# Energies on four column tiles with x stationary, turned by VectorE, and attention moved in four DMAs a unit

**Profiler page.** The page is one execution under the profiler, slowest core; times in us unless marked ns, Lnnn a source line. Parts: engine busy times, 40 slices in busy tenths (PEclk is TensorE's granted clock), DMA queues, the critical chain, the costliest instruction groups (busy, mean ns, idle before and its releaser), DMA issues.

```text
span 499.0 us, 18714 instructions; the slowest of 8 cores (490.9 to 499.0 us)
## 1 busy us (share of the span) xinstructions
PE 452.3 (91%) x7560; PEld 313.4 (63%) x7560; DVE 309.9 (62%) x648; ACT 341.6 (68%) x609; POOL 285.1 (57%) x428
## 2 busy tenths in 40 slices
PE   1699789999999999999999999999999999998875
PEld 1275557776667677666677666676776666765452
DVE  7423545776766766766677676776677666555432
ACT  1356727877787888777787778777877777883211
POOL 6414645666666666666666666666666666555600
PEclk9959959999999999999999999999999999999889
DMA  8970014577888887787887788888887765566673
GB/s 227 325 275 3 12 34 125 155 250 269 270 271 264 253 277 235 242 257 237 255 247 245 261 274 272 268 262 267 241 266 262 235 216 161 170 176 214 189 258 156
DMA packets 40164, 110.73 MB, mean 222 GB/s; under 512 B 7184, under 2 KB 7184, under 8 KB 40080
## 3 DMA queue, kind: packets, MB, share of 16 engines
q1 hardware_dynamic: 39936, 109.08, 69.5%
q10 hardware_dynamic: 144, 0.47, 0.3%
HBM read 63.39 MB, written 29.36 MB: 186 GB/s over the span
## 4 chain that ended last, share of the span: by engine, by line
POOL 39%; PE 26%; issue 21%; DVE 7%; SPq 1%; ACT 1%; POOLq 1%; DMA 0%; DVEq 0%
PE ps_m L660 11%; POOL att L326 10%; POOL cg L318 6%; POOL gscale L303 6%; POOL t L344 5%; PE ps_h L676 4%; DVE cent L520 3%; PE ps_e L694 3%; PE ps_m L652 3%; PE ps_z L633 2%; POOL rden_s L322 2%; POOL t L348 2%; PE ps_m L653 2%; PE ps_o L682 2%; POOL nw L337 1%
## 5 line engine op out<-in xcount | busy, mean ns | idle before, releaser
L386 ACT ACTIVATE hbd<-ps_h,h_bias,gscale 64x896 f32<-64x896 f32 x128 | 140.0, 1094 | 63.2 <-PE ps_h L676 61.5
L694 PEld LDWEIGHTS ps_e<-xt,hbd 128*60 128x60 f32 x4096 | 122.1, 139 | 22.8 <-ACT hbd L386 16.3
L694 PE MATMUL ps_e<-xt,hbd 128*60 128x28 f32 x4096 | 129.1, 220 | 0.0
L676 PE MATMUL ps_h<-xt,a_wts 64*64 64x448 f32 x512 | 117.2, 577 | 4.2 <-ACT a_wts L403 2.7
L682 PE MATMUL ps_o<-zt,v_wts 64*64 64x448 f32 x512 | 112.2, 555 | 6.8 <-DVE res L553 6.8
L633 PE MATMUL ps_z<-att_bd,xs 128*64 128x112 f32 x2048 | 112.8, 263 | 3.0 <-DMA att_bd<-att_t 2.8
L553 DVE SCALAR_TENSOR_TENSOR res<-ps_o,o_bias,xt 128x896 f32<-128x896 f32 x64 | 73.4, 1147 | 54.5 <-PE ps_o L682 51.4
L633 PEld LDWEIGHTS ps_z<-att_bd,xs 128*64 128x64 f32 x2048 | 100.4, 139 | 8.8 <-issue 4.4
L318 POOL TENSOR_TENSOR cg<-cent,g_all 128x448 f32<-128x448 f32 x32 | 36.6, 1144 | 95.1 <-DVE cent L520 95.1
L395 ACT ACTIVATE zt<-ps_z 128x896 f32<-128x896 f32 x64 | 58.7, 917 | 32.8 <-PE ps_z L633 32.8
L472 DVE BATCH_NORM_STATS2 stats<-xt 128x6 f32<-128x448 f32 x128 | 77.8, 616 | 1.2 <-DMA xt<-in_x_t 1.2
(11 more groups left out here) (59 smaller groups left out, 502.7 us busy)
## 6 DMA issues: line engine op xcount, KB each, us to landing
xs<-in_x_rows SPq DMA_DIRECT2D x64, 512.0 KB, 5.9
xt<-in_x_t SPq DMA_DIRECT2D x64, 448.0 KB, 7.2
out_t<-res SPq DMA_DIRECT2D x64, 448.0 KB, 5.2
att_bd<-att_t SPq DMA_DIRECT2D x256, 64.0 KB, 2.8
const<-in_consts ACTq DMA_DIRECT2D x1, 463.0 KB, 6.8
```

What stands on the lines that cost most here:

```text
L386: nc.scalar.activation(hbd[batch(b), q % 2, :, b, 0:ROWS].rearrange("p (y h) w -> p y h w", y=SIDES), ps_h[batch(b), :, 0:HALF].rearrange( ...
L676: h = nc.tensor.matmul(ps_h[batch(b), j, 0:HALF], a_wts[batch(b), q % W_SLOTS], columns(q, HALF * j, HALF)[batch(b)], start=True, stop=True)
L694: e = nc.tensor.matmul(ps_e[FOUR * c:FOUR * c + TALL, m * ROWS:(m + 1) * ROWS], hbd[:, q % 2, 2 * g + j].rearrange("p b w -> p (b w)")[:, ...
```

**Timings so far.**

| | before |
|---|---|
| median of 3 runs | 503.44 us (502.37 to 505.19) |
| profiled execution, its own time | 500.82 us |
| span of its slowest core | 499.0 us (cores 490.9 to 499.0) |
| TensorE matmuls busy | 452.3 us, 91% |
| ScalarE busy | 341.6 us, 68% |
| VectorE busy | 309.9 us, 62% |
| GpSimd busy | 285.1 us, 57% |
| granted TensorE clock, 100 to 400 us | full speed |
| share of the DMA engines, 100 to 400 us | 0.80 to 0.84 |
| chain that ended last, by engine | GpSimd 39%, TensorE 26%, issue 21%, VectorE 7% |

**Task.**

```python
q, k, v = (einsum('bcqd,ed->bcqe', gn(x), W) + b  for (Wq,bq), (Wk,bk), (Wv,bv))
energy  = einsum('bcqd,bckd->bcqk', q, k)
energy1 = einsum('al,bclv->bcav', w_c, energy)           # 14 x 14 mixing of the rows
energy1 = (energy1 - mean) * rsqrt(var + 1e-5) * ln_g + ln_b   # over the last axis
att     = softmax(energy1 / 8, axis=-1)
out     = x + einsum('bcal,bclv->bcav', att, v)
```

**Modification.**

`energies` swaps its operands: 28 columns of `x` are stationary and the 64 columns of a block-diagonal H are moving, on four column tiles of 32 instead of two of 64. The energies thus come out transposed in blocks of 32 x 32, and a VectorE transposition writes `en` in place of ScalarE's copy. It stands first in VectorE's step. `att_t` then has the layout of `att_bd`, and attention goes in four DMAs a unit, of 128 KB each, instead of eight of 64 KB.

```diff
--- before.py
+++ after.py
@@ -13,6 +13,7 @@
 P = 128
 
 QUAD = 32
+QUADS = 4
 PAIR = 2
 SETS = 2
 SIDES = 2
@@ -102,7 +104,7 @@
         h_bias = sb("h_bias", [P, B_SLOTS])
         o_bias = sb("o_bias", [P, B_SLOTS])
 
-        en = sb("en", [P, 2, 2, UNIT, BLOCKS, PAIR, SEQ])
+        en = sb("en", [P, 2, UNIT, N, QUAD])
         esum = sb("esum", [P, NB])
         cent = sb("cent", [P, NB, SEQ])
         cg = sb("cg", [P, NB, SEQ])
@@ -122,8 +124,8 @@
         rden = sb("rden", [P, NB])
         rden_s = sb("rden_s", [P, NB, PAIR])
         att = sb("att", [P, NB, QUAD])
-        att_t = sb("att_t", [P, 2, 2, UNIT, BLOCKS, QUAD])
-        att_bd = sb("att_bd", [P, BD_SLOTS, SETS, 4, UNIT, BLOCKS, QUAD])
+        att_t = sb("att_t", [P, 2, NB, QUAD])
+        att_bd = sb("att_bd", [P, BD_SLOTS, QUADS, UNIT, BLOCKS, SETS, QUAD])
 
         ps_h = psum("ps_h", [P, SIDES, 512])
         ps_z = psum("ps_z", [P, 2, 512])
@@ -194,7 +196,7 @@
         DMA = 16
         CLEARED = 9
         WEIGHTS = 3 + SETS
-        MOVES = 2 * SETS * 2
+        MOVES = QUADS
 
         block = ctx.enter_context(nc.Block())
 
@@ -249,13 +251,10 @@
                 k = u % BD_SLOTS
                 sp.wait_ge(att_t_ready, u + 1)
                 after(sp, z_mm, UNIT * (u - BD_SLOTS + 1))
-                for c in range(2):
-                    for b in range(SETS):
-                        for j in range(2):
-                            rows, to = FOUR * c + QUAD * b, FOUR * c + QUAD * j
-                            sp.dma_start(att_bd[to:to + QUAD, k, b, 2 * c + j].rearrange("p u i w -> p (u i w)"),
-                                         att_t[rows:rows + QUAD, u % 2, j].rearrange("p u i w -> p (u i w)")
-                                         ).then_inc(att_moved[k], DMA)
+                for t in range(QUADS):
+                    rows = slice(QUAD * t, QUAD * (t + 1))
+                    sp.dma_start(att_bd[rows, k, t].rearrange("p u m b w -> p (u m b w)"),
+                                 att_t[rows, u % 2].rearrange("p n w -> p (n w)")).then_inc(att_moved[k], DMA)
 
             for q in range(X_SLOTS):
                 load(q)
@@ -370,13 +369,6 @@
             nc.scalar.preload_act_table_set("natural_log_exp_and_others")
             act.wait_ge(cleared, CLEARED)
 
-            def energies_out(q):
-                act.wait_ge(e_mm, q + 1)
-                after(act, mix_mm, (q // UNIT - 2) + 1)
-                nc.scalar.activation(en[:, q // UNIT % 2, :, q % UNIT].rearrange("p j i s k -> p j i (s k)"),
-                                     ps_e[:, 0:HALF].rearrange("p (j i w) -> p j i w", j=2, w=ROWS),
-                                     ACT.Copy).then_inc(en_ready, 1)
-
             def h_out(q):
                 k = q % B_SLOTS
                 act.wait_ge(h_mm, SETS * (q + 1))
@@ -439,8 +431,6 @@
 
             for q in STEPS:
                 u = q // UNIT - 1
-                if has(q - 1):
-                    energies_out(q - 1)
                 if q % UNIT == 1 and unit(u):
                     first_rsqrt(u)
                 if has(q - Z_LAG):
@@ -509,6 +499,12 @@
                 nc.vector.tensor_scalar(o_bias[:, k:k + GN_PAIRS], o_sums, part["bv"], None,
                                         ALU.add).then_inc(o_bias_ready, 1)
 
+            def turn_energies(q):
+                dve.wait_ge(e_mm, q + 1)
+                after(dve, mix_mm, (q // UNIT - 2) + 1)
+                nc.vector.transpose(en[:, q // UNIT % 2, q % UNIT].rearrange("p n w -> p (n w)"),
+                                    ps_e[:]).then_inc(en_ready, 1)
+
             def row_sums(u):
                 dve.wait_ge(mix_mm, u + 1)
                 nc.vector.reduce_sum(esum[:], mixed, AX_X).then_inc(esum_ready, 1)
@@ -543,7 +539,7 @@
                 dve.wait_ge(att_ready, u + 1)
                 if unit(u - 2):
                     dve.wait_ge(att_moved[u % BD_SLOTS], moves(u - 2))
-                nc.vector.transpose(att_t[:, u % 2].rearrange("p j u i c -> p (j u i c)"),
+                nc.vector.transpose(att_t[:, u % 2].rearrange("p n c -> p (n c)"),
                                     att[:].rearrange("p n c -> p (n c)")).then_inc(att_t_ready, 1)
 
             def result(q):
@@ -572,6 +568,8 @@
                 even = q % UNIT == 0
                 if q == -4:
                     product_of_weights()
+                if has(q - 1):
+                    turn_energies(q - 1)
                 if even and unit(u - 1):
                     maxima(u - 1)
                 if not even and unit(u - 1):
@@ -632,7 +630,7 @@
                     for b in range(SETS):
                         z = nc.tensor.matmul(ps_z[other(b), i // (BLOCKS // 2), at:at + 2 * DATA],
                                              xs[:, q % XS_SLOTS, b, i],
-                                             att_bd[:, u % BD_SLOTS, b, :, q % UNIT, i, 0:ROWS],
+                                             att_bd[:, u % BD_SLOTS, :, q % UNIT, i, b, 0:ROWS],
                                              start=True, stop=True)
                 z.then_inc(z_mm, 1)
 
@@ -658,7 +656,7 @@
                 after(pe, cent_ready, u)
                 for s in range(PAIR):
                     m = nc.tensor.matmul(mixed, part[f"mix{s}"],
-                                         en[:, u % 2, :, :, :, s].rearrange("p j u i k -> p (j u i) k"),
+                                         en[:, u % 2, :, :, SEQ * s:SEQ * (s + 1)].rearrange("p j n k -> p (j n) k"),
                                          start=s == 0, stop=s == PAIR - 1)
                 m.then_inc(mix_mm, 1)
 
@@ -687,13 +685,13 @@
             def energies(q):
                 pe.wait_ge(hbd_ready, SETS * (q + 1))
                 after(pe, en_ready, q)
-                for j in range(2):
-                    for i in range(BLOCKS):
-                        for c in range(2):
-                            g, m = 2 * i + c, BLOCKS * j + i
-                            e = nc.tensor.matmul(ps_e[FOUR * c:FOUR * c + TALL, m * ROWS:(m + 1) * ROWS],
-                                                 hbd[:, q % 2, 2 * g + j].rearrange("p b w -> p (b w)")[:, 0:TALL],
-                                                 columns(q, g * DATA + j * ROWS, ROWS), start=True, stop=True)
+                for m in range(BLOCKS):
+                    for t in range(QUADS):
+                        slot = QUADS * m + t
+                        e = nc.tensor.matmul(ps_e[QUAD * t:QUAD * t + ROWS, m * FOUR:(m + 1) * FOUR],
+                                             columns(q, slot * ROWS, ROWS),
+                                             hbd[:, q % 2, slot].rearrange("p b w -> p (b w)"),
+                                             start=True, stop=True)
                 e.then_inc(e_mm, 1)
 
             for q in STEPS:
```

**Forecast.** The prediction took a loop through GpSimd and VectorE, not TensorE, as the bound, at 13.4 us per two-step unit. The odd step's transposition adds 0.6 us x 32 units, 19 us, giving 521 us, range 508 to 531.

**Outcome.** New time over old: 1.0418, so slower.

The changed kernel took 523.16 us (median of 4 runs, 522.32 to 527.3) against 502.9 us of the kernel before on the same chip: ratio 1.0418, 95% interval 1.0345 to 1.049. It is 20 us slower, near the 521 us that were predicted.

The account below looks back on a forecast made before the run.

Parts of the forecast that it names:

- the odd step's transposition: VectorE, right ahead of den: predicted to run at once and push den, rden, rden_s and att by about 0.6 us.
- The size of the transposition: VectorE: 1024 columns take 1237 ns, so one of 512 columns was predicted to take about 0.62 us.
- The even step's transposition: VectorE, even step: predicted to land where VectorE idles ahead of tmax and cost nothing.
- The energies: TensorE batch outside the loop: estimated at 1.3 to 2.0 us a step against 1.95.
- 492 us if TensorE were the bound: Strongest opposing case: TensorE is the bound, energies fall to 1.3 us, VectorE's waits swallow the turn; about 492 us.
- over 530 us if the four tiles did not overlap: TensorE energies: if the four column tiles don't overlap, the kernel was predicted to go over 530 us.
- a saving on TensorE would only lengthen its wait: TensorE energies: a saving only lengthens its wait; a loss up to 0.5 us a step would hide there.
- The forecast loop: Loop through GpSimd and VectorE, from gshift to the next gshift: predicted to set the 13.4 us period per two-step unit.

**Why the prediction was right.**

**What sets the period.** The prediction took the loop gshift, mixing, centring, square sums, softmax sums, reciprocals, att, Newton steps, gshift as the limit, and not TensorE, though TensorE was busy 48 of every 50 us. That held. The change took 0.85 us of energies out of each step (1.95 to 1.10 us), and TensorE's wait for gshift, which GpSimd makes and the mixing stands behind, grew from 0.47 to 1.64 us a unit. With the odd step's transposition of the energies behind the reciprocals and all else of the change kept, the units at the full clock took 13.43 us, as before the change, and the kernel took 501.98 us against 504.97 us of the kernel before (ratio 0.9956, interval 0.9918 to 0.9993): TensorE's saving does not shorten a unit.

**The main cause.** In the odd step the VectorE transposition of the energies stands between the square sums (ssum) and the softmax sums (den), and VectorE takes its instructions in the order of its program; everything behind it on the loop came 0.6 us later. The unit's period went from 13.44 to 14.03 us, GpSimd's wait for the reciprocals from 1.43 to 2.03 us. Two runs show it from both sides: with it moved behind the reciprocals, the loss is gone; with a transposition of the same size that nobody reads added to the old kernel, first in every step, the time rises by 3.58% (3.4 to 3.76), 18 us where the whole change cost 21. The Trainium skill, PSUM — Partial Sum Buffer, section Engine vs sequencer instructions, says of VectorE's queue that it is strictly first in, first out. The trace agrees, since den started 1.17 us after ssum with its data long there (the exponentials had ended by 267.4 us, den started at 271.05).

**The size of the transposition.** It was estimated at 0.62 us, as half of a transposition of 1024 columns, and took 0.70 us. What counts on the loop is the distance to the next start, 0.63 us (271.05 - 270.42), and the unit grew by 0.59 us. The prediction took 0.6 us times 32 units, 19 us; the old kernel with the unread transposition in every step lost 18.0 us.

**The even step's transposition.** It was to fall where VectorE idles ahead of the maxima (tmax) and cost nothing. That was right: the old kernel with the unread transposition in even steps alone took 1.001 (0.9964 to 1.0055) of its time.

**The energies.** The estimate was 1.3 to 2.0 us a step, and 1.10 us was measured: this term was mis-sized. Four tiles instead of two, with 64 moving columns instead of 28, made a batch 1.95/1.10 = 1.8 times as fast. The Trainium skill, TensorEngine Tiling (Array Packing), section Theoretical Speedup, allows up to four times the speed where a small dimension is at most 32 and up to two times where it is at most 64. The step between the two, a factor of two, is near the 1.8 measured here. The error did not enter the sum, as the batch stands outside the loop. The prediction's two other times, 492 us if TensorE were the bound and over 530 us if the four tiles did not overlap, were given without a sum; neither condition held, as a batch of 1.10 us shortened no unit and the tiles did overlap.

**The step that was missing, and the luck.** The prediction said that a saving on TensorE would only lengthen its wait. Two other things came with it. They can be read on the slowest core of each profile, where `rden_s` (the scaled reciprocals on GpSimd) marks the units:

| us | before | after | more |
|---|---|---|---|
| up to the first `rden_s` | 56.6 | 53.2 | -3.4 |
| the first 26 periods, each at 13.44 or 14.03 | 349.4 | 364.8 | 15.4 |
| what single ones of these were longer | 3.2 | 14.6 | 11.4 |
| the last 5 periods | 62.1 | 63.5 | 1.4 |
| after the last `rden_s` | 27.7 | 24.7 | -3.0 |
| span | 499.0 | 520.8 | 21.8 |

The forecast loop accounts for 15.4 and 1.4 us of the 21.8. The 11.4 us come mainly from the lower clock. Between 100 and 400 us the granted clock was full (2.4 GHz) throughout in the kernel before; after the change it fell to half (1.2 GHz) now and then. Of the 12 long periods of the changed kernel 11 hold a mixing, which is part of the loop, at the lower clock (2.11 to 3.33 us instead of 1.75), and in 8 of these the period is longer by just what the mixing is, to 0.01 us: 15.48 against 14.03 us where the mixing took 3.21 us.

Start and end were 6.4 us shorter; on the end all cores agree (27.4 to 28.4 us before, 24.4 to 25.2 after), while the start varies by 8 us between the cores of the kernel before. The kernel with the transposition behind the reciprocals has both as well, 14.4 us of longer units and an end of 24.7 us, so that in it they nearly cancel. The forecast was thus right in its mechanism and nearly right in that term; that the total came within 2 us of 521 is in part luck, as the prediction had neither the 11 us nor the 6 us.

The lower clock came with long standstills of TensorE. In the changed kernel all 54 falls on its eight cores between 100 and 450 us came during or within 2 us after one of 1.46 to 2.41 us; with the unread transposition in the old kernel TensorE never stood longer than 1.07 us there, and no core's clock fell. An exception, one of 33 falls with the transposition behind the reciprocals, began 2.4 us after a standstill of only 0.87 us, so the length alone does not decide. One wide matmul more a unit, laid into the wait, shortened the wait to 1.5 us at most and made the falls fewer, 31 instead of 54, but the time stayed at 522.71 us. No run took the falls away from the changed kernel, so what it would take without them is not shown.

**What to carry to other kernels.**

Ask of work that moves to another engine not how busy that engine is, but what stands behind it in the engine's order: of two equal VectorE instructions, 0.7 us each, one cost 18 us over the kernel and the other nothing, at a VectorE load of 65 to 67%. The place can be read ahead of time: follow the chain of waits once around the period, and look for the gap between neighbours on it (here the square sums and the softmax sums, none) against the idle time elsewhere (1.20 us ahead of the maxima). TensorE was 96% busy here and not the bound: it waited once a period for the same semaphore, and 0.85 us less work a step shortened no period. Nor is work taken from such an engine free of effect: it stood still longer, and in part of the units its clock was lower afterwards.

**What the runs showed that was not expected.**

TensorE seems to run out of instructions. In the changed kernel some batches of small matmuls stop in the middle with nothing to wait for. Between 150 and 350 us its slowest core shows 4.3 us of waits for nothing that the profile shows (1.9, 1.0, 0.8 and 0.6), the old kernel 1.1 us, and the old one with the unread transposition none. One stop on the timeline of the changed kernel:

```profile
99.48 0.85 PE L691 MATMUL ps_e<-hbd,xt 128*28 128x64 f32 x43
102.36 0.53 PE L691 MATMUL ps_e<-hbd,xt 128*28 128x64 f32 x21 [2.02 <-issue]
102.82 3.25 PE L631 MATMUL ps_z<-att_bd,xs 128*64 128x112 f32 x32
```

The same in short stretches: TensorE's busy time, granted clock, DMA share and GB/s:

```profile
101.00:102.00 1.00, 0.00 (x0) 1.00 0.98 386
...
103.00:104.00 1.00, 1.00 (x14) 0.50 0.75 215
```

The batch breaks after 43 of 64 matmuls for 2.02 us, while the DMA engines are full (share 0.98), and the clock falls to half right behind it: the attended batch takes 3.25 us instead of 1.75. Counted by the records of TensorE, the stops stand at the same places on several cores (behind 1,091, 1,341 and 1,590 matmuls of the span), about 250 apart or a half of that; 125 matmuls with a weight load each are 250 instructions, and a packet of the instruction queue has 16 KB. The changed kernel with six of its eight groups of energies issued twice (112 matmuls in 1.77 us) fetched 84 such packets instead of 60 for 6144 more instructions, 256 to a packet; its stops reached 2.9 us and it took 555.73 us, though each batch was still shorter than the 1.95 us of the old kernel. The reading that fits is that the matmuls went through the program faster than it was delivered; no run changed the delivery alone. The Trainium skill, Runtime: NRT & Kernel Launch, section Instruction fetch mechanics, says that the program comes in blocks of 16 KB, 256 instructions, by its own DMA queue, and that this fetch is hidden. The spacing of the stops and the packets agree with the block. That the fetch is hidden holds here for the old kernel, whose energies batches have no such stop, and nearly for the old one with the unread transposition (a few breaks of up to 0.6 us on single cores, at the same places). It does not hold for the changed one, and there the measurement decides. No run lightened the data DMAs alone, so how much their load adds to these stops is open.
